# Mamba's last gate product in halves, and a new order of work in the first chunks of the two FFNs

## The diff under test

In Mamba, POOL computes the low parts of piece 0 and the first half of piece 1 of the weights, no longer the second half of piece 1. The last gate product is done in two instructions, one for each block of 128 columns, each with its own signal; PE turns back each block on its own signal, and the last output matmuls go block by block over both output halves. In FFN f, POOL computes the second half of piece 1 before the first scores, and of the rest some pieces behind the signal that the turned coefficients are ready. PE's waits on `w_low` follow. The statistics of two chunks (f) or of the last chunk (g) move on DVE from step 2 to steps 8 and 10 (f) or step 8 (g) of chunk 0, and the inverses on POOL behind the scores and the weights of chunk 1. `turn_z(1)` moves from step 6 to step 5.

```diff
--- before.py
+++ after.py
@@ -394,10 +394,10 @@
                         times_x(k, int(name[2]))
 
             pool.wait_ge(last_product, 1)
-            for i in range(2):
+            for i, at in enumerate((slice(0, None), slice(0, 2 * CHUNK))):
                 pool.wait_ge(hi_ready, i + 1)
-                pool.tensor_tensor(shared.weights[1][:, i, :], shared.even[:, i, :],
-                                   shared.weights[0][:, i, :].bitcast(FP32), ALU.subtract)
+                pool.tensor_tensor(shared.weights[1][:, i, at], shared.even[:, i, at],
+                                   shared.weights[0][:, i, at].bitcast(FP32), ALU.subtract)
 
         @block.tensor
         def _(pe):
@@ -527,18 +527,15 @@
                                                 skip_group_check=True)
                 last.then_inc(nsum_done, 1)
 
-            def last_out(i, p):
-
-                if p == 0:
-                    wait_freed(pe, "back1", CHUNKS - 1)
-                    take(f"out{i}", CHUNKS - 1)
-                out = bank(f"out{i}", CHUNKS - 1)
-                for e in range(PE_E * p, PE_E * (p + 1)):
+            def last_out(i, blocks):
+
+                out = take(f"out{i}", CHUNKS - 1) if blocks[0] == 0 else bank(f"out{i}", CHUNKS - 1)
+                for e in blocks:
                     for h in range(2):
                         last = nc.tensor.matmul(out[:, h * D:(h + 1) * D], in_time(gated[:, e, :])[:, i, h, :],
                                                 outw[:, e, :], start=e == 0 and h == 0, stop=e == KE - 1,
                                                 skip_group_check=True)
-                if p == PASSES - 1:
+                if blocks[-1] == KE - 1:
                     done(f"out{i}", CHUNKS - 1, last)
 
             pe.wait_ge(const_ready, 1)
@@ -575,23 +572,25 @@
                     for b in (2, 3):
                         pe.wait_ge(free[b], HEAD_TAKEN[b])
                 if M == ALL_UNITS - 1:
-                    last_out(0, 0)
+                    wait_freed(pe, "back1", CHUNKS - 1)
+                    last_out(0, (0, 1))
                 if M >= 2:
                     nsum(M - 2)
             nsum(ALL_UNITS - 2)
             nsum(ALL_UNITS - 1)
-            last_out(1, 0)
+            last_out(1, (0, 1))
             pe.wait_ge(scan_done, PE_E * ALL_UNITS)
             pe.wait_ge(mult_done, ALL_UNITS - len(pool_units))
-            pe.wait_ge(gate_done, PASSES * CHUNKS)
-            for name, out in LAST_BACK.items():
+            for i, (name, out) in enumerate(LAST_BACK.items()):
                 e = int(name[4])
+                pe.wait_ge(gate_done, PASSES * CHUNKS + i)
                 for t in range(TILES):
                     last = nc.tensor.transpose(out[:, t * P:(t + 1) * P], gate[1][:, t, e * P:(e + 1) * P], ident[:, :])
                 last.then_inc(last_full, 1)
-            pe.wait_ge(last_free, len(LAST_BACK))
-            last_out(0, 1)
-            last_out(1, 1)
+            for n, name in enumerate(LAST_BACK):
+                pe.wait_ge(last_free, n + 1)
+                for i in range(2):
+                    last_out(i, (int(name[4]),))
 
         @block.scalar
         def _(act):
@@ -920,7 +919,11 @@
             u = U[:, M % U_RING, :, :]
             nc.vector.tensor_tensor(u, u, C[:, M % C_RING, :].unsqueeze(1).to_broadcast([P, PE_E, CHUNK]),
                                     ALU.mult).then_inc(last_product, 1)
-            part("gate1", CHUNKS - 1)
+            dve.wait_ge(nsum_done, ALL_UNITS)
+            dve.wait_ge(gate_ready, CHUNKS)
+            for e in range(PE_E, KE):
+                g = gate[1][:, :, P * e:P * (e + 1)]
+                nc.vector.tensor_tensor(g, g, y[:, :, P * (e - PE_E):P * (e - PE_E + 1)], ALU.mult).then_inc(gate_done, 1)
             wait_full(dve, "query", CHUNKS + len(ASKED) - 1)
             for turned in ("turn0", "turn1"):
                 wait_freed(dve, turned, CHUNKS + len(ASKED) - 1)
@@ -1183,22 +1186,26 @@
 
             if first:
                 low(2, (2, 3))
+                low(1, (2, 3))
             scores(0)
             if first:
                 low(3, (0, 1))
             weights(0)
             if first:
+                pool.wait_ge(turned_C_ready, 1)
+                low(2, (0, 1))
                 low(3, (2, 3))
-                inverse(2, 1)
-                inverse(6, 2)
-                low(2, (0, 1))
-            else:
-                pool.wait_ge(var_ready, 1)
-                pool.tensor_tensor(norms.inv[:, LATE_TILES, 0], norms.var[:, LATE_TILES], mhalf[:, :],
-                                   ALU.pow).then_inc(inv_ready, 1)
             for c in range(1, CHUNKS):
                 scores(c)
+                if c == 1 and first:
+                    inverse(2, 1)
+                elif c == 1:
+                    pool.wait_ge(var_ready, 1)
+                    pool.tensor_tensor(norms.inv[:, LATE_TILES, 0], norms.var[:, LATE_TILES], mhalf[:, :],
+                                       ALU.pow).then_inc(inv_ready, 1)
                 weights(c)
+                if first and c == 1:
+                    inverse(6, 2)
                 if first and c == 2:
                     inverse(3, 3)
                     inverse(7, 4)
@@ -1245,8 +1252,8 @@
 
                 if i == 0:
                     need(pe, z_ready, c)
-                if first and n == KH:
-                    pe.wait_ge(w_low, 4)
+                if first and n in (KH - 2, KH):
+                    pe.wait_ge(w_low, 2 if n < KH else 4)
                 need(pe, g_free, n - 1)
                 split_mm(psG[:, i % 2, :], column(2 * i if i < KH else KH + i)).then_inc(g_full, 1)
                 if i < KH:
@@ -1257,8 +1264,8 @@
                 n = KM * c + i
                 if i == 0:
                     need(pe, out_free, 2 * c)
-                if first and n in (0, TILES):
-                    pe.wait_ge(w_low, 1 if n == 0 else 3)
+                if first and n in (0, KH // 2, KH):
+                    pe.wait_ge(w_low, 1 + 2 * n // (KH // 2))
                 pe.wait_ge(lo_ready, n + 1)
                 for j in range(TILES):
                     for m, (a, b) in enumerate(TERMS):
@@ -1549,19 +1556,20 @@
                     if first:
                         low_wq()
                     normalise_softmax(0)
-                if i == 2:
-                    if first:
-                        statistics(2)
-                        statistics(6)
-                    else:
-                        late_statistics()
                 if i == 3:
                     coefficients(0, (0, 1))
                 if i == 4:
                     last_expert(coefficients(0, (2, 3)))
                     turn_coefficients()
-                if i == 6:
+                if i == 5:
                     turn_z(1)
+                if i == 8:
+                    if first:
+                        statistics(2)
+                    else:
+                        late_statistics()
+                if i == 10 and first:
+                    statistics(6)
 
             def behind(c, i):
 
```

## The computation

```python
# Mamba, the end of a block
y = ys.transpose(1, 0, 2) + x * W_D
y = y * jax.nn.silu(skip)
return resid + y @ out_w.T

# FFN; x is the layernorm of the residual
queries = (hidden_states @ W_q).reshape(2, n, RETRIEVAL // 2)
routing = jnp.einsum('tnd,tdk->tnk', queries, keys)
scores2, idx2 = jax.lax.top_k(routing, TOP_K)
...
scores, pk = jax.lax.top_k(all_scores, TOP_K)
...
ew = jnp.einsum('nh,nkh->nk', x, de)
ew = jax.nn.silu(ew) * jax.nn.softmax(scores, axis=-1)
experts_states = jnp.einsum('nk,nkh->nh', ew, ue).reshape(b, s, h)
mlp = jax.nn.silu(x @ gate_w) * (x @ up_w) @ down_w
return mlp.reshape(b, s, h) + experts_states
```

## Baseline

| what | value |
|---|---|
| median of 3 runs | 1860.4 us (1860.34 to 1862.27) |
| profiled execution: own time, span | 1861.13 us, 1859.4 us |
| PE busy | 1708.3 us (92%) |
| DVE busy | 1471.9 us (79%) |
| ACT busy | 1074.5 us (58%) |
| POOL busy | 1100.7 us (59%) |
| FFN f: first matmul of chunk 0, first matmul of chunk 1 | 916.90 us, 973.59 us |
| FFN g: the same | 1479.53 us, 1528.16 us |

### One profiled run, no edit

The page is one execution under the profiler, slowest core; times in us unless marked ns, Lnnn a source line. Parts: engine busy times, 40 slices in busy tenths (PEclk is TensorE's granted clock), DMA queues, the critical chain, the costliest instruction groups (busy, mean ns, idle before and its releaser), DMA issues. The chain is left out here.

```text
span 1859.4 us, 26380 instructions
## 1 busy us (share of the span) xinstructions
PE 1708.3 (92%) x9245; PEld 1343.9 (72%) x9245; DVE 1471.9 (79%) x2310; ACT 1074.5 (58%) x1871; POOL 1100.7 (59%) x711
## 2 busy tenths in 40 slices
PE   6888989899898989966889999999999899999999
PEld 2455566565666666655778888888888788888888
DVE  4889999999999999999787767776345586666664
ACT  5877787778778787777534444443443444444442
POOL 2889999999999999999842222220454332222220
PEclk9898999999999999978999999999999999999999
DMA  6223333233333233244011111121000011111111
GB/s 200 81 79 99 107 93 102 87 112 90 108 93 102 94 104 100 95 148 144 7 35 35 35 35 35 35 57 24 7 0 0 1 46 43 46 38 46 46 46 46
DMA packets 113918, 125.63 MB, mean 68 GB/s; under 512 B 18816, under 2 KB 66048, under 8 KB 113664
## 3 DMA queue, kind: packets, MB, share of 16 engines
q1 hardware_dynamic: 113792, 124.03, 22.9%
HBM read 95.14 MB, written 4.72 MB: 54 GB/s over the span
## 5 line engine op out<-in xcount | busy, mean ns | idle before, releaser
L383 POOL TENSOR_TENSOR m_U<-m_U,m_C 128x1024 f32<-128x1024 f32 x255 | 600.6, 2367 | 26.2 <-DVE m_U L890 15.9
L525 PEld LDWEIGHTS m_y<-ident,m_U 128*128 128x128 f32 x2048 | 252.0, 148 | 117.0 <-issue 71.3
L890 DVE TENSOR_TENSOR_SCAN m_U<-m_dA,m_carry,m_U 128x512 f32<-128x512 f32 x256 | 310.8, 1265 | 5.0 <-ACT m_dA L758 4.6
L525 PE MATMUL m_y<-ident,m_U 128*128 128x128 f32 x2048 | 284.4, 285 | 29.2 <-POOL m_U L383 29.0
L890 DVE TENSOR_TENSOR_SCAN m_U<-m_dA,m_U 128x512 f32<-128x512 f32 x256 | 296.2, 1206 | 11.5 <-ACT m_dA L758 8.2
L758 ACT ACTIVATE m_dA<-high,m_negA 128x512 f32<-128x512 f32 x256 | 172.4, 685 | 74.1 <-DVE m_U L890 73.8
L758 ACT ACTIVATE m_dA<-even,m_negA 128x512 f32<-128x512 f32 x256 | 170.8, 684 | 56.1 <-DVE m_U L890 55.1
L1165 POOL TENSOR_TENSOR SW<-g_Rt 128x512 f32<-128x512 f32 x32 | 40.8, 1306 | 253.5 <-DMA g_CT<-SW 235.2
L1165 POOL TENSOR_TENSOR SW<-f_Rt 128x512 f32<-128x512 f32 x32 | 42.0, 1340 | 229.2 <-DMA f_CT<-SW 225.5
L506 PE MATMUL m_psB<-m_stack,m_pick 128*128 128x512 f32 x196 | 101.3, 517 | 33.5 <-DVE m_U L873 33.2
L873 DVE TENSOR_TENSOR m_U<-even,m_psB 128x1024 f32<-128x1024 f32 x100 | 120.0, 1200 | 12.4 <-PE m_psB L506 12.1
(11 more groups left out here) (389 smaller groups left out, 4416.4 us busy)
## 6 DMA issues: line engine op xcount, KB each, us to landing
m_C<-bc_rows SPq DMA_DIRECT2D x256, 256.0 KB, 3.2
m_B<-bc_rows SPq DMA_DIRECT2D x60, 256.0 KB, 3.6
f_CT<-SW SPq DMA_DIRECT2D x128, 64.0 KB, 2.1
g_CT<-SW SPq DMA_DIRECT2D x128, 64.0 KB, 2.0
even<-in_ffn_w SPq DMA_DIRECT2D x16, 256.0 KB, 4.8
f_z_raw<-f_turned_z SPq DMA_DIRECT2D x112, 32.0 KB, 1.9
g_z_raw<-g_turned_z SPq DMA_DIRECT2D x112, 32.0 KB, 1.9
out<-res SPq DMA_DIRECT2D x7, 512.0 KB, 2.8
```

The costliest lines, as they stand in the source:

```text
L383: pool.tensor_tensor(u, u, C[:, M % C_RING, :].unsqueeze(1).to_broadcast([P, PE_E, CHUNK]), ALU.mult).then_inc(hc_ready, 1)
L525: last = nc.tensor.matmul(y[:, t, j * P:(j + 1) * P], U[:, M % U_RING, j, t * P:(t + 1) * P], ident[:, :], start=False, stop=n == N - 1, i ...
L890: nc.vector.tensor_tensor_scan(u, dA[:, s % A_RING, :], u, carry[:, e, n:n + 1] if q else 0.0, ALU.mult, ALU.add).then_inc(scan_done, 1)
```

## A guess before measuring

The prediction took PE as the bounding engine, idle at three places. Its gains of 2.2 (seam), 0.6 (clock), 3.7 (chunk 0 of FFN f) and 0.2 us (FFN g) sum to 6.7 us, giving 1853.7 us, range 1849.5 to 1857.5 us.

## Timing with the edit

New time over old: 0.9974, so close to no change.

| | before | after |
|---|---|---|
| median of 10 runs | 1861.72 us | 1856.94 us |
| ratio, 95% interval | | 0.9974 (0.9965 to 0.9984) |
| profiled execution: own time, span | 1861.13 us, 1859.4 us | 1856.6 us, 1854.9 us |
| last product of Mamba (DVE) to first matmul of FFN f | 11.68 us | 10.02 us |
| PE's pause ahead of FFN f | 2.23 us | 1.05 us |

The account below looks back on a forecast made before the run.

Parts of the forecast that it names:

- The seam: End of Mamba to FFN f: with half a piece less on POOL and the gate in halves, FFN f starts 2.2 us earlier.
- The term for the halves: End of Mamba: PE starts its last 3.73 us of output about a microsecond sooner, so DVE ends near 914.4 us.
- The clock behind the seam: First four microseconds of FFN f, at granted clock 0.57: a shorter pause before them removes part of that, counted as 0.6 us.
- Chunk 0 of FFN f: Coefficients turned about 4.9 us sooner, most of PE's 4.22 us wait goes; chunk 1 starts 3.7 us earlier relative to the seam.
- The return of the statistics: Steps 8 and 10 of FFN f's chunk 0: between products the last four outputs need, DVE becomes last; 2.5 us taken back.
- FFN g: DVE waits for PE's step 4 anyway; coefficients move up only about 0.4 us, and 0.2 us of it reaches chunk 1.

## Afterwards

### Why the prediction was right on the whole and wrong in its largest step

The kernel became 4.8 us faster (1861.72 to 1856.94 us). The main cause is the end of Mamba: half a piece of POOL's subtractions was taken away from behind the last product. With only the changes to the end of Mamba the kernel was 3.6 us faster than before; with the changed kernel and that half piece put back it was only 0.7 us faster, which is not clear of zero. The forecast was 1853.7 us, between 1849.5 and 1857.5 us, so the total came out 3.2 us above the likeliest value and inside the range. That it lies inside is in part luck: the largest term failed, the clock gave back more than twice its term, and in the traces only 2.6 of the 4.8 us lie behind Mamba's last product. The other 2 us lie ahead of it, where nothing was changed, and stay unexplained.

- **The seam (from Mamba's last product on DVE to the first matmul of FFN f), forecast 2.2 us, measured 1.66 us.** The forecast let POOL end at +7.5 us and DVE at +7.8 us after POOL's start, a microsecond earlier on DVE because the gate comes in halves. The mechanism was right for POOL: its two subtractions took 7.82 instead of 9.98 us and DVE became the last engine. The term for the halves was mis-sized: they moved DVE's end by 0.49 us. PE could not use the first half when it was ready, since it was busy with earlier output matmuls for another microsecond. With the gate in one instruction and POOL's half piece still left out, the seam was 0.47 us longer.
- **The clock behind the seam, forecast 0.6 us, measured 1.59 us.** The forecast took part of the half-speed stretch away, but all of it went. The granted clock in the first 4 us of FFN f rose from 0.57 to 1.00, and step 0 fell from 4.43 to 2.84 us. In all six profiled kernels that leave the half piece out of Mamba, PE paused for 1.05 us there and the clock stayed; in the two that have it, PE paused for 2.23 and 2.72 us, and the clock was 0.57. The Trainium skill, in "TensorE: Matmul & The Clock Gate", section "What's actually happening", gives two states of the engine's clock, 1.2 and 2.4 GHz, and says that the lower one is the default and that activity releases it. The means here fit: 0.57 is a stretch spent mostly at 1.2 GHz, and 1.00 one wholly at 2.4 GHz. So the clock nearly doubled what the shorter seam gave: 1.59 us beside 1.66 us.
- **Chunk 0 of FFN f, forecast 3.7 us, measured 0.52 us. This step failed.** It said that once the statistics no longer stand ahead of the coefficients these are turned 4.9 us sooner, that most of PE's wait of 4.22 us goes, and that 2.5 us are taken back at the end. The first half was right: counted from step 1, the transposition ended 5.1 us sooner and the wait for the coefficients fell from 3.09 to 0.67 us. But PE's idle time in the chunk fell only from 6.2 to 5.6 us. Two costs were missed. First, POOL's last four subtractions, now started by the end of the transposition, ran beside the normalisation of z on DVE, which took 4.31 instead of 1.38 us, and PE then waited 1.33 us. With the same subtractions moved ahead, the normalisation took 1.37 us and three of the four coefficient instructions lengthened in its place, from 0.75 to 1.77 us each, so the contention is shown; that it caused all of PE's 1.33 us is not, since a wait of 1.26 us stayed. Second, the statistics at step 10 stand between products that the last outputs need. They made a wait of 2.44 us, and this let the granted clock fall to 0.64 in the 4.5 us behind it. Without both statistics chunk 1 started 4.2 us sooner and the kernel took 1852.48 us. The return of the statistics was thus sized at 2.5 us where it cost 4.2 us: 2.5 us of waits, and nearly all the rest by the clock, which was left out. What stood before that deduction was too large as well: 3.7 + 2.5 = 6.2 us were counted on, and without the statistics the stretch behind step 0 was 4.7 us shorter (52.26 to 47.55 us).
- **The contention in the rows.** Three of the four normalising instructions took 1.38 us instead of 0.41 us; the second and the third started 0.11 us behind one of POOL's subtractions. The fourth started 0.07 us after POOL's last subtraction had ended, and took 0.40 us. Each lengthened coefficient instruction grew by 1.02 us. One of POOL's subtractions takes 1.26 us elsewhere (5.03 us for four). The Trainium skill, "SBUF — State Buffer", section "Who interferes with whom", says that VectorE and GpSimd share one pair of ports, that an instruction with two SBUF inputs contends there with a GpSimd instruction that reads SBUF, and that a `tensor_scalar` can enter a mode that takes the pair, in which the one that issues second stands still for the whole of the other's instruction. The rows agree with it for the coefficients, which have two inputs in SBUF. For the normalisation they fit, but that it ran in that mode is not shown.
- **Behind chunk 0 of FFN f, forecast nothing, measured a loss of 0.7 us.** Chunks 1 to 7 took 327.9 and 328.0 us in the two kernels with the old order and 328.3 to 328.7 us in the five with the new one (a sixth, with an added tile, apart). Why was not examined. It takes up the whole gain of 0.52 us in chunk 0.
- **FFN g, forecast a gain of 0.2 us, measured a loss of 0.37 us.** Its chunk 0 took 48.63 us before and 48.66 us with the old order, but 48.9 to 49.4 us in the six profiled kernels with the new one. DVE had to wait 0.78 us for PE's step 4, so the transposition ended 23.8 us after the chunk's start in both, not 0.4 us sooner. The low part of z, the last thing that chunk 1 waits for, took 1.49 us instead of 1.22 us. That does not explain the loss in every kernel: with the gate in one instruction it took 1.30 us, began 0.27 us later in the chunk, and chunk 0 was 48.97 us long. The cause stays open.

### What to carry to other kernels

At a seam where all engines meet, find the one that ends last and move its work that nobody needs yet to where it idles in the next block; finer steps on the other engines bring nothing until then. When work is moved off one critical stretch, price where it lands: the engine it lands on, the neighbour engine that then slows it, and the wait that follows, with the clock that this wait may cost. A long wait that disappears is no gain until the sum of all waits of the bounding engine has been compared, in the chunks behind it too.

### What the hardware showed that was not expected

- In these stretches PE's pauses of 1.05, 1.33, 1.38 and, with POOL's last pieces ahead of the coefficients, 1.70 us left the granted clock at 1.00; behind pauses of 2.23, 2.44, 2.72, 3.23, 4.22 and 4.41 us it was lower in the next microseconds (means between 0.57 and 0.88 over 3 to 13 us). At the seam a pause shorter by 1.2 us was worth 1.59 us of clock beside the 1.66 us of the seam.
- A tile of 32 bytes per partition, allocated in the middle of FFN f's tiles, made matmuls longer on a PE that was busy all the time at a granted clock of 1.00: 283 instead of 279 ns with H as operand, 398 instead of 393 ns with `z_odd`, and 2.8 us more from chunk 1 to FFN g. The same instructions without the new tile took 279 and 393 ns. Why the placement matters was not examined.
- A very small instruction can lengthen most beside POOL: a copy of 8 elements per partition took 0.17 us alone and 1.01 us beside POOL's scores, read in the kernel without statistics. It does not always: in the kernel after, a copy of the same size beside POOL's scores took 0.17 us.
